# Attention inside a hybrid layer: two groups of heads in one accumulator, value blocks 48 columns wide

## The chip, the cores and the metric

One core of a Trainium2 chip runs the whole program. The time is that of the device in microseconds, the median of several executions. A profile is one further execution, recorded by the hardware profiler, with its own time.

## The reference, cut to what matters

The layer is a state-space block, a mixture-of-experts block (8 experts, two chosen for each token), the sparse attention below, and the same mixture of experts again. Each adds its result to the residual x, of 8 batches x 512 tokens x 128 channels, float32, and normalises its input first.

```
h, dh = 16, 8
mask = (j % 32 == 0) | (abs(i - j) <= 64)
q, k, v = split(x @ w_qkv + b_qkv)            # each [b, 16, 512, 8]
scores = where(mask, q @ k.T * dh ** -0.5, -inf)
out = softmax(scores) @ v                      # [b, 512, 128]
return out @ w_out + b_out
```

Only the attention is touched by the change.

## The kernel before, in words

Each engine has one hand-written program in order; semaphores tie them together. Stages follow each other as state space, experts, attention, experts, and some work of a neighbour is woven into each by hand.

**The attention stage** goes through the 8 batches b in steps (`att_step` on TensorE, VectorE and ScalarE). Step b on TensorE is `att_heads(b)`, `att_scores(b + 1)` and `att_max(b + 1)` (the row maxima of the next batch, which VectorE reduces in `att_maxima`), then the last `att_spread(b, 3)`, `att_project(b + 2)` and `att_out(b)`. The maxima are turned, split in three bf16 parts by ScalarE and GpSimd, and SyncE stores them by six transfers as extra rows of `qs`; `att_heads` waits for these. The same goes for the parts of q and k, stored and loaded over DRAM by 25 transfers (`stack`), a step ahead.

**Heads.** 16 heads of 8 channels, in G = 4 groups of R = 4. Scores are held with the keys on the partitions. `near(h)` makes those of the band for one head in one of two PSUM buffers, ScalarE takes the exponential into `pt`. `far(g)` makes those of the 16 strided keys for a group, 16 partitions a head at 32 r. `sums(g)` multiplies by the values: one product of 128 columns with `vs_` for the far keys, and 16 products (4 key tiles x 4 heads) with `va`, a block of 16 columns for a head: 8 values, a one for the softmax denominator in column 8, and zeros. Head r of the group writes 16 partitions from 32 r, so half of the accumulator (PSUM bank 6 or 7 by turns) is unused.

**Normalising.** For each group ScalarE copies the accumulator to `ots`, `att_spread` multiplies by a 0/1 matrix `den_pick` that puts each head's denominator on all its rows (bank 0), and VectorE's `att_normalise` takes the reciprocal (line 1889) and the product (line 1891) into `otn`. `att_out` adds, for each of 4 row tiles, the bias and four products with `wo_sb`, one a group (lines 1430 and 1433). `att_residual` adds the result to x.

On TensorE `sums(g)` for groups 0 to 2 stand behind head 5, 9 and 13, `att_spread` of groups 0 to 2 behind head 6, 10 and 14, and the last group's spread behind the maxima of the next batch. VectorE's step takes the normalisations 0 to 2 in turn, then `att_maxima(b + 1)`, normalisation 3, `att_inputs(b + 2)` (biases added to q, k and the values) and the residual.

**Woven in.** In step 0 VectorE adds the previous expert stage's results (`moe_finish`, in three parts), in steps 1 and 6 it makes the statistics, the variances and the normalised input for the second half of the attention and for the first half of the following expert stage: one part behind each of the normalisations 0, 1 and 2. ScalarE takes the square root of these variances ahead of head 10 (line 740). TensorE transposes these inputs inside `att_scores` of that step. Behind the residual of step 6 VectorE makes the routing of the expert stage, GpSimd then scatters the rows (32 indirect transfers, line 639), SyncE loads the down weights (line 466, behind the last residual) and then the blocks of sorted rows (line 432).

**Set-up.** GpSimd's `att_constants` and SyncE's `attention_loads` are done during the first expert stage, the latter in the middle of the queue of block loads and stores.

Of the kernel before, what the change touches and what calls it, by code (L numbers as in the profile page):

```python
# [5 lines left out]
def hybrid_layer_kernel(nc, x, w_in, b_in, w_gate, b_gate, conv_w, conv_b, a_log, d_skip, w_delta,  # L6
# [17 lines left out]
    ALU = mybir.AluOpType  # L24
# [11 lines left out]
    P = 128  # L36
# [47 lines left out]
    VA = 16  # L84
    SLOTS = 2 * R
# [3 lines left out]
    with ctx:  # L89
# [138 lines left out]
        wo_sb = tmp("wo_sb", [P, G, D])  # L228
# [3 lines left out]
        bv_all = tmp("bv_all", [P, NH, DH])  # L232
# [4 lines left out]
        va = tmp("va", [P, 2, TB, NH, VA])  # L237
# [9 lines left out]
        otn = tmp("otn", [P, G, L])  # L247
# [118 lines left out]
        def _(sp):  # L366
# [108 lines left out]
            def attention_loads():  # L475
# [4 lines left out]
                         (bv_all[:, :, :], bv.rearrange("(a h d) -> a h d", a=1, h=NH).to_broadcast([P, NH, DH])),  # L480
# [8 lines left out]
                for r in range(R):  # L489
                    sp.dma_start(wo_sb[32 * r:32 * r + DH, :, :],  # L490
                                 att_w_out.rearrange("(g r d) n -> r d g n", g=G, r=R)[r]).then_inc(a_wo, 16)
# [76 lines left out]
        def _(pool):  # L568
# [108 lines left out]
            def att_constants():  # L677
# [5 lines left out]
                nc.gpsimd.memset(va[:, :, :, :, DH:DH + 1], 1.0).then_inc(a_cst, 1)  # L683
                for r in range(R):
                    pool.wait_ge(a_cst, 5 + r)
                    nc.gpsimd.memset(vs_[32 * r:32 * r + KS_N, :, :, 32 * r + DH:32 * r + DH + 1], 1.0).then_inc(a_cst, 1)
                pool.wait_ge(a_cst, 5 + R)
# [45 lines left out]
        def _(act):  # L733
# [190 lines left out]
            def att_exps(b, p, at_head=None):  # L924
                def sums(g):
                    act.wait_ge(a_pv, NH * b + R * (g + 1))

                    if not (isinstance(b, int) and b == 0 and g < 2):
                        act.wait_ge(a_on, G * b + g - 1)
                    nc.scalar.activation(ots[:, g % 2, :], bank[6 + g % 2][:, :], ACT.Copy).then_inc(a_ot, 1)  # L930

                for h_ in range(NH):
# [82 lines left out]
        def _(pe):  # L1015
# [223 lines left out]
            def att_project_first(part):  # L1239
# [3 lines left out]
                if part == 0:  # L1243
                    pe.wait_ge(a_w, 16 * 9)
                    pe.wait_ge(a_cst, 10)
# [19 lines left out]
            def att_project(b, p):  # L1265
# [3 lines left out]
                if isinstance(b, int) and b == 1:  # L1269
                    pe.wait_ge(a_qf, 1)  # L1270
                elif not (isinstance(b, int) and b == 0):
                    pe.wait_ge(a_ot, G * (b - 1))
# [15 lines left out]
            def att_scores(b, p, k, between=None):  # L1288
# [5 lines left out]
                else:  # L1294
                    pe.wait_ge(a_ef, G * b)
                    pe.wait_ge(a_rd, G * b - 1)
# [40 lines left out]
            def att_heads(b, p, k, last, counts=None):  # L1337
# [38 lines left out]
                def sums(g):  # L1376
                    acc = bank[6 + g % 2]
                    if counts and g == 1:
# [4 lines left out]
                    if not (isinstance(b, int) and b == 0 and g < 2):  # L1383
# [655 lines left out]
```

## Time and profile before

| | us |
|---|---|
| median of 3 runs | 1916.42 |
| lowest and highest | 1910.38, 1927.8 |
| the profiled execution | 1927.25 |
| its span, first to last instruction | 1925.4 |

Busy over the span: TensorE's products 81%, its weight loads 42%, VectorE 58%, ScalarE 39%, GpSimd 35%. The mean granted clock of TensorE is 0.893 of full. The attention stage runs from about 975 to 1587 us. Busy shares are means over stages with different limits, so the parts below are read from stretches.

### The profile page before, as it was taken

What the parts mean: (1) busy time and instruction counts of PE and PEld (TensorE: products, weight loads), DVE (VectorE), ACT (ScalarE), POOL (GpSimd) and SP (SyncE); (2) the same over time, 40 slices, a digit from 0 to 9 for tenths busy, and PEclk for the clock granted to TensorE, in tenths of its full rate; (3) what the DMA queues carried; (4) which work ended last, traced back from release to release, by engine and by line L of the source; (5) the groups of instructions that cost most, each with busy time, mean ns of one, the idle gap of its engine ahead of it and who ended that gap; (6) DMA issues with size and microseconds to landing.
All of it is one profiled execution on the core that took longest, in us unless ns stands there. A gap on an engine that the chain in (4) does not pass through costs nothing. (4 is left out here: it accounts for less than half of the span.)

```text
span 1925.4 us, 25706 instructions
## 1 busy us (share of the span) xinstructions
PE 1558.0 (81%) x7892; PEld 803.9 (42%) x7917; DVE 1110.8 (58%) x1732; ACT 744.1 (39%) x1159; POOL 673.7 (35%) x473
## 2 busy tenths in 40 slices
PE   4768878878856579979979879889887887999990
PEld 2323323323323256656633324333432444665660
DVE  5688988988987535325356554564565443432341
ACT  3555445445532134435423324324323133443440
POOL 3665665565553803560052101110110060235006
PEclk9789989989977889989988979998998788999995
DMA  8211111111111112231322202202202012122113
GB/s 253 88 66 45 66 67 44 65 66 47 63 49 44 59 53 59 63 88 44 82 53 53 51 1 51 46 7 50 51 15 37 1 40 73 54 67 74 44 41 85
DMA packets 105195, 111.19 MB, mean 58 GB/s; under 512 B 17810, under 2 KB 96148, under 8 KB 100500
## 3 DMA queue, kind: packets, MB, share of 16 engines
q1 hardware_dynamic: 96916, 93.22, 17.0%
q0 software_dynamic: 8192, 16.79, 3.1%
q8 instruction: 57, 0.93, 0.2%
q14 instruction: 30, 0.25, 0.0%
HBM read 77.19 MB, written 32.37 MB: 57 GB/s over the span
## 5 line engine op out<-in xcount | busy, mean ns | idle before, releaser
L619 POOL TENSOR_TENSOR dbu<-u,wd_sb 128x1024 f32<-128x1024 f32 x128 | 301.0, 2354 | 163.0 <-DVE h L1624 161.0
L1122 PE MATMUL score<-hc,ident 128*128 128x512 f32 x512 | 287.0, 689 | 5.6 <-DVE gated L1603 5.6
L1766 DVE TENSOR_TENSOR hid<-sg,score 128x512 f32<-128x512 f32 x156 | 107.2, 687 | 301.9 <-PE score L1179 291.2
L1624 DVE TENSOR_TENSOR_SCAN h<-bank,dbu 128x512 f32<-128x512 f32 x176 | 208.8, 1209 | 41.0 <-POOL dbu L619 35.8
L1889 DVE RECIPROCAL otn<-bank 128x512 f32<-128x512 f32 x32 | 107.4, 3358 | 198.6 <-PE bank L1425 198.6
L841 ACT ACTIVATE bank<-dt,a_neg 128x512 f32<-128x512 f32 x176 | 120.9, 688 | 238.6 <-DVE h L1624 237.3
L1196 PEld LDWEIGHTS bank<-wd_sb,hidT 128*128 128x128 f32 x1248 | 153.0, 193 | 47.9 <-issue 47.6
L673 POOL DMA_INDIRECT xnT<-sorted_y,row x96 | 91.2, 950 | 228.0 <-DMA sorted_y<-y_sb 200.1
L1179 PE MATMUL bank<-wg_sb,xgT 128*128 x312 | 168.2, 622 | 2.5 <-ACT xgT L858 2.5
L1196 PE MATMUL bank<-wd_sb,hidT 128*128 x1248 | 166.7, 277 | 3.3 <-ACT hidT L872 3.3
L1179 PE MATMUL score<-wu_sb,xgT 128*128 x312 | 164.2, 608 | 0.0
L872 ACT ACTIVATE hidT<-score 128x512 f32<-128x512 f32 x156 | 93.0, 596 | 173.2 <-PE score L1187 172.0
L1113 PE MATMUL score<-bc,pick 96*128 96x512 bf16 x128 | 55.8, 436 | 127.2 <-DVE hc L1596 119.0
L707 POOL TENSOR_TENSOR qk_r<-qk_r,m_p 16x512 f32<-16x512 f32 x8 | 9.1, 1144 | 414.2 <-ACT m_p L920 414.2
L1596 DVE TENSOR_TENSOR hc<-h,score 128x1024 f32<-128x1024 f32 x128 | 153.0, 1195 | 0.7 <-PE score L1113 0.7
L1122 PEld LDWEIGHTS score<-hc,ident 128*128 128x128 f32 x512 | 112.1, 221 | 98.7 <-issue 92.7
L1875 DVE TENSOR_REDUCE mxw<-score 128x4 f32<-128x768 f32 (+1 forms) x128 | 132.0, 1084 | 22.1 <-PE score L1325 19.7
L639 POOL DMA_INDIRECT sorted_x<-xna_late,row x64 | 62.1, 971 | 167.8 <-DVE expert L1737 148.8
L865 ACT ACTIVATE sg<-bank 128x512 f32<-128x512 f32 x156 | 93.2, 597 | 48.9 <-PE bank L1179 48.8
L1187 PE MATMUL score<-ident,hid 128*128 128x128 f32 x624 | 99.4, 283 | 10.8 <-DVE hid L1766 10.6
L1319 PE MATMUL score<-consts_b,identb 128*128 128x512 bf16 x256 | 82.6, 407 | 31.1 <-DVE mxw L1875 30.7
L1113 PEld LDWEIGHTS score<-bc,pick 96*128 96x128 bf16 x128 | 12.7, 99 | 217.7 <-DVE hc L1596 201.7
(205 smaller groups left out, 2391.5 us busy)
## 6 DMA issues: line engine op xcount, KB each, us to landing
wd_sb<-b_rows SPq DMA_DIRECT2D x32, 1024.0 KB, 4.7
xg<-sorted_x SPq DMA_DIRECT2D x156, 64.0 KB
sorted_y<-y_sb SPq DMA_DIRECT2D x156, 64.0 KB
qk_parts<-qk_p SPq DMA_DIRECT2D x8, 768.0 KB, 3.7
qs<-qk_parts SPq DMA_DIRECT2D x96, 64.0 KB
ks<-qk_parts SPq DMA_DIRECT2D x96, 64.0 KB
sorted_x<-zeros SPq DMA_DIRECT2D x2, 2496.0 KB, 24.2
wd_sb<-in_L_ffn_Wdown_dram SPq DMA_DIRECT2D x2, 2048.0 KB, 8.0
```

The source lines that it names most:

```text
L619: nc.gpsimd.tensor_tensor(dbu[:, n % 2, :, :], u[:, p, :, :], b_sb[:, n % (2 * QUAD), None, :].to_broadcast([P, J, L]), ALU.mult).then_inc ...
L841: nc.scalar.activation(decay[i % DECAYS][:, :], dt[:, p, j, :], ACT.Exp, scale=a_neg[:, j, n:n + 1]).then_inc(s_da, 1)
L865: nc.scalar.activation(sg[:, p, :], bank[p][:, :], ACT.Silu).then_inc(s_sg, 1)
L1122: mm = nc.tensor.matmul(bank_y[j][:, :], ident[:, :], hc[:, q, j, :], start=(n == 0), stop=(n == NS - 1))
L1179: nc.tensor.matmul(out[:, None, :], xgT[:, p, :], w[:, ds(e, 1), :], start=True, stop=True).then_inc(done, 1)
L1187: mm = nc.tensor.transpose(bank[4][:, ts(ch, P)], hid[:, p, ts(ch, P)], ident[:, :])
L1196: mm = nc.tensor.matmul(bank[6][:, None, 0:P], hidT[:, p, ch, :], wd_sb[:, ds(e, 1), ch, :], start=(ch == 0), stop=(ch == HC - 1))
L1596: vec.tensor_tensor(hc[:, q, :, :], h[:, q, :, :], bank_c[:, None, :].to_broadcast([P, J, L]), ALU.mult).then_inc(s_hc, 1)
L1624: vec.tensor_tensor_scan(h[:, n % 2, j, :], decay[(J * n + j) % DECAYS][:, :], dbu[:, n % 2, j, :], 0.0, ALU.mult, ALU.add).then_inc(s_h, 1)
L1766: vec.tensor_tensor(hid[:, p, :], sg[:, p, :], bank[2 + p][:, :], ALU.mult).then_inc(s_hd, 1)
L1875: vec.tensor_reduce(mxw[:, qt, :, 2 * g:2 * g + 2], score[(G * qt + g) % 2][:, :, lo:hi].rearrange("p (z m) k -> p z m k", z=2), AX.X, ALU ...
L1889: vec.reciprocal(otn[:, g, :], bank[0][:, :]).then_inc(a_rd, 1)
```

## The change

Groups 0 and 1 (and 2 and 3) share one accumulator: in each strip of 32 partitions the first group's head has the lower 16, the second's the upper 16. The value block of a head in `va` gets 48 columns: for the even group of a pair the first 32 are read (values, then zeros), for the odd group the last 32 (zeros, then values). `sums` is still called once a group with the same 16 products; only the first group of a pair starts the accumulator. ScalarE's copy, the spread, the reciprocal, the product and the products with `wo_sb` come once a pair, twice a batch: the first spread stands behind head 11, the second where the fourth stood. On VectorE the woven-in parts now stand as: the first ahead of the first normalisation, the other two behind it. `wo_sb` is loaded by 8 transfers in place of 4, the value bias four times as wide, the adds of the values are twice as many, and there are more small constants.

```diff
+    PAIRS = G // 2
-        va = tmp("va", [P, 2, TB, NH, VA])
+        va = tmp("va", [P, 2, TB * PAIRS, R, 3 * VA])
...
+                wo = att_w_out.rearrange("(q e r d) n -> e r d q n", q=PAIRS, e=2, r=R)
+                for e in range(2):
+                    for r in range(R):
+                        at = 32 * r + VA * e
+                        sp.dma_start(wo_sb[at:at + DH, :, :], wo[e, r]).then_inc(a_wo, 16)
...
-                    if h_ >= R + 1 and (h_ - R - 1) % R == 0:
-                        sums((h_ - R - 1) // R)
-                sums(G - 1)
+                    if h_ == 2 * R + 1:
+                        sums(0)
+                sums(1)
...
-                    nc.tensor.matmul(acc[:, :], vs_[:, p, g, :], pts[:, g % 2, :], start=True, stop=False,
+                    nc.tensor.matmul(acc[:, :], vs_[:, p, g, :], pts[:, g % 2, :], start=(e == 0), stop=False,
...
-                            mm = nc.tensor.matmul(acc[32 * r:32 * r + VA, q0 + lo:q0 + hi], va[:, p, kt, h_, :],
+                            mm = nc.tensor.matmul(acc[32 * r:32 * r + 2 * VA, q0 + lo:q0 + hi],
+                                                  va[:, p, PAIRS * kt + q, r, VA * e:VA * (e + 2)],
...
-                    if h_ >= R + 2 and (h_ - R - 2) % R == 0:
-                        att_spread(b, (h_ - R - 2) // R, last)
+                    if h_ == 2 * R + 3:
+                        att_spread(b, 0, last)
...
-                    for g in range(G):
-                        mm = nc.tensor.matmul(bank[0][:, ts(t, P)], otn[:, g, ts(t, P)], wo_sb[:, g, :], start=False,
-                                              stop=(g == G - 1), skip_group_check=True)
+                    for q in range(PAIRS):
+                        mm = nc.tensor.matmul(bank[0][:, ts(t, P)], otn[:, q, ts(t, P)], wo_sb[:, q, :], start=False,
+                                              stop=(q == PAIRS - 1), skip_group_check=True)
...
+            def att_values(p, ps):
+                halves = lambda a: a.rearrange("p (m e r d) -> p e m r d", e=2, r=R, d=DH)
+                for e in range(2):
+                    at = 2 * VA * e
+                    vi = vec.tensor_tensor(va[:, p, :, :, at:at + DH], halves(ps[:, :])[:, e],
+                                           halves(bv_all.rearrange("p t h d -> p (t h d)"))[:, e], ALU.add)
+                return vi
...
-                for g in range(G - 1):
-                    att_normalise(b, g)
-
-                    if between:
-                        between[g]()
+                if between:
+                    between[0]()
+                att_normalise(b, 0)
+                if between:
+                    between[1]()
+                    between[2]()
                 att_maxima(b + 1)
-                att_normalise(b, G - 1)
+                att_normalise(b, 1)
```

## Rows read from the trace of the kernel before

**Rows 1.** Busy time by stretch: heads of step 3, whole steps 3 and 4.
```profile
core 0: us, PE busy (x) PEld busy (x) DVE busy (x) ACT busy (x) POOL busy (x), PEclk, DMA share, GB/s
1231.50:1263.90 32.40, 31.90 (x256) 12.82 (x259) 12.27 (x7) 18.53 (x23) 1.51 (x1) 1.00 0.36 74
...
1231.30:1297.20 65.90, 59.57 (x482) 25.69 (x483) 37.50 (x36) 23.61 (x30) 6.32 (x5) 0.97 0.18 38
1297.20:1372.80 75.60, 67.12 (x482) 27.27 (x485) 37.51 (x36) 23.71 (x30) 6.61 (x5) 0.86 0.16 33
```

**Rows 2.** Timeline of TensorE in steps 2 and 3: start, length, what.
```profile
1225.68 1.16 PE L1433 MATMUL bank<-wo_sb,otn 128*128 128x128 f32 x8
1226.76 0.48 PE L1430 MATMUL bank<-bo_row,ones_row 1*128 1x128 f32 x2
...
1239.74 1.71 PE L1394 MATMUL bank<-pt,va 128*16 128x192 f32 x32
...
1242.41 1.12 PE L1425 MATMUL bank<-ots,wd_sb 128*128 128x512 f32 x2
1243.37 0.59 PE L1364 MATMUL score<-consts_b,identb 128*128 128x512 bf16 x2
...
1263.90 1.13 PE L1301 MATMUL bank<-ks,qs 48*128 48x16 bf16 x64
```

**Rows 3.** Timeline of VectorE in the same steps.
```profile
1226.85 0.78 DVE L1859 TENSOR_TENSOR vs_<-score,bv_str 16x32 f32<-16x32 f32 x4
...
1265.07 1.29 DVE L1869 TENSOR_REDUCE mxs<-bank 128x32 f32<-128x512 f32 x2 [0.62 <-PE bank L1301]
```

**Rows 4.** Timeline of step 0 where the heads end, both engines.
```profile
1045.81 1.13 PE L1301 MATMUL bank<-ks,qs 48*128 48x16 bf16 x64
...
1048.63 1.28 DVE L1869 TENSOR_REDUCE mxs<-bank 128x32 f32<-128x512 f32 x2
```

**Rows 5.** Timeline of step 6: head 12, the maxima, the out-projection.
```profile
1467.99 1.03 PE L1364 MATMUL score<-consts_b,identb 128*128 128x512 bf16 x2 [6.25 <-ACT pt L943]
...
1482.41 1.13 PE L1301 MATMUL bank<-ks,qs 48*128 48x16 bf16 x64
...
1487.29 1.28 DVE L1869 TENSOR_REDUCE mxs<-bank 128x32 f32<-128x512 f32 x2
...
1525.45 2.08 PE L1433 MATMUL bank<-wo_sb,otn 128*128 128x128 f32 x8
```

**Rows 6.** Busy time by stretch: the woven-in transposes and router products of step 6.
```profile
1489.50:1507.00 17.50, 16.66 (x79) 9.76 (x80) 5.42 (x6) 2.39 (x4) 0.00 (x0) 0.60 0.00 0
```

**Rows 7.** Timeline at the end of the attention stage, all engines.
```profile
1587.66 0.37 SPq L466 DMA_DIRECT2D wd_sb<-in_L_ffn_Wdown_dram  x1
...
1589.78 0.97 POOL L639 DMA_INDIRECT sorted_x<-xna_early,row  x1 [0.30 <-issue]
...
1597.91 0.45 PE L1176 MATMUL score<-ident,xg 128*128 128x128 f32 x1 [11.00 <-DMA xg<-sorted_x]
```

**Rows 8.** The scatters (line 639), all 128: from issue to landing.
```profile
DMA to landing us min/median/max: 2.2/2.2/6.9
```

**Rows 9.** Timeline: transfers of the maxima, steps before 0 and 2; TensorE's start.
```profile
1000.12 4.17 SPq L529 DMA_DIRECT2D qs<-m_p  x6
...
1005.62 0.10 PEld L1348 LDWEIGHTS bank<-consts_b,identb 128*128 128x128 bf16 x1 [5.67 <-issue]
...
1223.41 4.05 SPq L529 DMA_DIRECT2D qs<-m_p  x6
```

**Rows 10.** Weight loads by line: duration in ns min/median/max, first and last start.
```profile
L1394 PEld LDWEIGHTS bank<-pt,va x512: 92/97/151, 1020.8 to 1563.7; 128*16 128x16 f32 x171
...
L1433 PEld LDWEIGHTS bank<-wo_sb,otn x256: 186/192/333, 1077.2 to 1586.3; 128*128 128x128 f32 x128
```

**Rows 11.** Timeline of the set-up in the first expert stage: GpSimd, SyncE, TensorE.
```profile
827.52 0.98 POOL L673 DMA_INDIRECT xnT<-sorted_y,row  x1 [25.49 <-DMA sorted_y<-y_sb]
...
845.60 1.36 SPq L490 DMA_DIRECT2D wo_sb<-in_L_attn_b_w_out_dram  x4
...
850.92 0.48 PE L1176 MATMUL score<-ident,xg 128*128 128x128 f32 x1 [5.05 <-DMA xg<-sorted_x]
```

More of the change, by code:

```diff
@@ L246, in hybrid_layer_kernel @@
         ots = tmp("ots", [P, 2, L])
-        otn = tmp("otn", [P, G, L])
+        otn = tmp("otn", [P, PAIRS, L])
         scr.close()
@@ L924, in att_exps, with sums @@
             def att_exps(b, p, at_head=None):
[L925 to L930, printed above, removed]
+                def sums(q):
+                    act.wait_ge(a_pv, NH * b + 2 * R * (q + 1))
+                    if not (isinstance(b, int) and b == 0):
+                        act.wait_ge(a_on, PAIRS * b + q - 1)
+                    nc.scalar.activation(ots[:, q, :], bank[6 + q][:, :], ACT.Copy).then_inc(a_ot, 1)
                 for h_ in range(NH):
@@ L1408, in att_heads, with att_spread @@
                         moe_counts(counts, 0)
-                    if h_ >= R + 2 and (h_ - R - 2) % R == 0:
-                        att_spread(b, (h_ - R - 2) // R, last)
+                    if h_ == 2 * R + 3:
+                        att_spread(b, 0, last)
                 sums(G - 1)
-            def att_spread(b, g, last):
-                pe.wait_ge(a_ot, G * b + g + 1)
-                if g == 0 and isinstance(b, int) and b == 0:
+            def att_spread(b, q, last):
+                pe.wait_ge(a_ot, PAIRS * b + q + 1)
+                if q == 0 and isinstance(b, int) and b == 0:
                     pe.wait_ge(a_ma, 1)
-                elif g == 0:
+                elif q == 0:
                     pe.wait_ge(a_res, b)
-                elif g == G - 1 and not last:
+                elif not last:
                     pe.wait_ge(a_ma, 3 * (b + 1) + 1)
                 else:
-                    pe.wait_ge(a_rd, G * b + g)
-                nc.tensor.matmul(bank[0][:, :], den_pick, ots[:, g % 2, :], start=True, stop=True).then_inc(a_dn, 1)
+                    pe.wait_ge(a_rd, PAIRS * b + q)
+                nc.tensor.matmul(bank[0][:, :], den_pick, ots[:, q, :], start=True, stop=True).then_inc(a_dn, 1)
             def att_out(b):
-                pe.wait_ge(a_on, G * (b + 1))
+                pe.wait_ge(a_on, PAIRS * (b + 1))
                 for t in range(TB):
@@ L1854, in att_inputs @@
                     dve.wait_ge(a_pv, NH * (b - 1))
-                vec.tensor_tensor(va[:, p, :, :, 0:DH], bank[2][:, :].rearrange("p (t h d) -> p t h d", t=TB, h=NH),
-                                  bv_all[:, None, :, :].to_broadcast([P, TB, NH, DH]), ALU.add)
-                for r in range(R):
-                    rows = slice(32 * r, 32 * r + KS_N)
-                    vi = vec.tensor_tensor(vs_[rows, p, :, 32 * r:32 * r + DH], bank[4][rows, 0:G * DH].rearrange("p (g d) -> p g d", g=G),
-                                           bv_str[rows, :, :], ALU.add)
-                vi.then_inc(a_va, 1)
+                att_values(p, bank[2])
+                att_far_values(p, bank[4]).then_inc(a_va, 1)
             def att_maxima(b):
@@ L1982, in _ @@
                         moe_route(stages[:k].count("moe"), 0)
-                    for g in range(G):
-                        att_normalise(B - 1, g)
+                    for q in range(PAIRS):
+                        att_normalise(B - 1, q)
                     att_residual(B - 1)
@@ L2020 @@
     neg = lambda seen: _np.where(seen, 0.0, -1.0e30)
-    spread = (p == 32 * (_np.arange(128)[None, :] // 32) + 8) * 1.0
+    spread = (p == 16 * (_np.arange(128)[None, :] // 16) + 8) * 1.0
     consts = _np.concatenate([neg(near | (c % 32 == 0)), neg(near | (p % 32 == 0)), neg(~covered), spread], axis=1)
```

73 lines of the change are left out of this document (39 added, 34 removed).

## Prediction

> **What bounds the kernel now.** I read first the busy time by stretch, over the attention stage from 975 to 1587 us, since the change touches only that. The stage goes in eight steps, one a batch; step b holds the heads of batch b, the score maxima of batch b + 1, the projection of b + 2 and the out-projection of b. In the heads of step 3 TensorE is busy 31.90 of 32.40 us [rows 1], so what leaves TensorE there leaves the span. Next the timeline of TensorE and VectorE at the joints. The maxima stretch behind it is VectorE's: the first reduction starts 1.17 us behind TensorE's start at 1263.90 [rows 2, 3], and TensorE waits for each next one. In the out-projection VectorE has nothing but the residual left, which waits for TensorE, so the stretch is TensorE's again. VectorE's reciprocals among the heads are covered in most steps. They aren't in steps 0, 1 and 6, where layer-norm or routing work is woven in: in step 0 the maxima start at 1048.63 while TensorE was there at 1045.81 [rows 4], in step 6 at 1487.29 against 1482.41 [rows 5]. The last step is not on the path: TensorE is done at about 1587 and stands 11.00 us until the first expert block arrives [rows 7], which waits for GpSimd's scatters, and those for the routing behind the residual of step 6.
>
> **The change, part by part.** The profiled execution took 1927.25 us for a span of 1925.4; the median of the three timed runs is 1916.42, so the profiled one is 10.8 slower. I sum the saving on the profile and take it from the median.
>
> (a) Spreads. Four a batch become two. Removing one gives 0.96 us, from the start of the spread at 1242.41 to the next product at 1243.37 [rows 2]: 1.92 a step. The head exponentials run behind TensorE with room, and the copy that the kept spread needs is finished a head before it.
>
> (b) Out-projection. Each of four row tiles has the bias product and then 8 records for four groups, 1.08 us from 1225.68 to 1226.76 [rows 2]. Half of them go: 0.54 x 4 = 2.2 us a step.
>
> (c) Value products. The number, the moving columns and the strips (32 partitions each) stay; the weight block goes from 16 to 32 columns and the result fills the strip. Such a group takes 1.71 us for 32 records [rows 2], which is four strips side by side: in turn they would need 6.7 (0.96 us for 1024 columns in the spread, 16 x 2 x 224 columns here). No row shows 32 columns in a strip. The load of 16 columns takes 97 ns and that of 128 columns of the same type 192 [rows 10]. Along that line 16 columns more cost 13 ns, 32 x 13 = 0.43 us a group if nothing covers it, 12 us over the 28 groups of steps 0 to 6. At 97 ns or so, 32 loads are 3.1 us inside a group of 1.71, so loads overlap each other and the products now. I take 0, as the nearest rows (16 columns, 97 ns, hidden) say, with 0 to 12 for the range; I see no gain in it.
> The Trainium skill ("TensorE: Matmul & The Clock Gate", LDWEIGHTS) has the load time as the number of columns over 1.2, so 13 ns for 16 and 27 ns for 32. By it a load would double. Its section on packing adds that loads overlap running products only in another row group, and here all four strips use the same rows. Taken together they would make the sum 12 us smaller. The 97 ns of the row doesn't agree with the first figure, nor the 1.71 us with the second.
>
> (d) Copies and normalising. Two ScalarE copies, two reciprocals and two products fewer a batch. In steps 2 to 5 they are off the path. In steps 0, 1 and 6 the third normalisation and what is woven behind it delay the maxima. With the change that work comes earlier (statistics ahead of the kept spread, the rest right behind it), so the maxima follow TensorE by 1.17 us. Step 0 gains 1048.63 - 1045.81 - 1.17 = 1.65; step 6 gains 1487.29 - 1482.41 - 1.17 = 3.7 [rows 3, 4, 5]. Step 1 repeats step 6 within 0.1 us: 3.7.
>
> (e) A loss in the same steps 1 and 6. ScalarE holds a square root ahead of head 10's exponential; it needs the variances, which VectorE now takes behind the first normalisation. Before, that was the second one, fed by the spread behind head 10; now it is fed by the spread behind head 11. A head is about 1.0 us (from the end of the value products at 1241.45 to the spread at 1242.41, [rows 2]), so TensorE's stall of 6.25 us [rows 5] ends 1.0 later against its own work, which eats the 0.96 of the first spread removed. Steps 1 and 6 keep one spread, not two. Behind the waiting ScalarE stand the exponentials of heads 10 and 11, and TensorE's head 12 behind those.
>
> (f) The clock. In step 6 the late maxima leave TensorE idle, and it then does the transposes and router products at 0.60 of the clock, 16.66 us busy in 17.5 [rows 6]. At full clock that would be 10 us; reductions and copies bound part of it, so of the 6.7 I take half, 3.5 (0 to 6.7). Steps 0 and 1 have the same drop with less work behind it: 1.5 each (0 to 3). In step 6 the out-projection is at half clock too, 2.08 us for 8 records [rows 5]: halving saves 4 x 1.0 = 4.1 in place of 2.2.
>
> (g) The last step. Its 1.9 + 4 us end before TensorE's idle and count nothing by themselves. But the 2 MB weight load that waits for the last residual is issued at 1587.66, just ahead of the last scatter at 1589.78, and TensorE's first block comes 8.1 us behind that scatter [rows 7]. Scatters land after 2.2 us as a rule and 6.9 at most [rows 8]. With the weight load 6 us earlier the last scatters should land nearer to 2.2: I take 3 (0 to 4).
>
> (h) Set-up. SyncE issues four more loads of the output weight, 0.34 us each by the 1.36 for four, in the queue ahead of a block load that TensorE already awaits for 5.05 us [rows 11]: 1.4. The value bias is loaded four times as wide (192 KB more): 1 more, 0 to 2. Taken: -2.4. GpSimd's larger memsets and its four or five small ones stand before a wait of 25.49 us and cost nothing [rows 11]; without that cover 2 us.
>
> (i) VectorE's value adds are twice as many: four of 0.78 us together become eight, and one of 512 columns becomes two of 256: +0.8 us a step [rows 3]. The out-projection hides it: adds end at 1227.6, heads start at 1231.1, and with the change about 1228.4 against 1229. If that cover went, it would be 0.3 a step. The maxima rows also must have landed. In step 0 they took 5.5 us from the first issue (1000.12) to the first load of weights (1005.62); in step 2 they were issued at 1223.41, so they land at 1228.9 [rows 9], just ahead of the new end of the out-projection. That is the next thing late; I take 0 (0 to 2.2 a step).
>
> Sum: steps 2 to 5, 4 x 4.1 = 16.4; step 0, 1.9 + 1.7 + 1.5 + 2.2 = 7.3; step 1, 0.9 + 3.7 + 1.5 + 2.2 = 8.3; step 6, 0.9 + 3.7 + 3.5 + 4.1 = 12.2; the tail 3; set-up -2.4. Together **44.8 us**. The profiled execution would come to 1882.5, the median to 1916.4 - 44.8 = **1871.6**, say 1871.
>
> **The rivals.**
> *Weight loads show* (10%). If (c) costs its full 12 us, 1883. For it: more columns do cost more [rows 10]. Against: loads are covered now.
> *The maxima's transfers take the place of the out-projection* (8%). All of (b) in steps 0 to 5 would be lost, 13 us: 1884. For it: the slack computed in (i) is 0 to 1 us. Against: steps 3 to 5 have more.
> *The clock at the heads' start* (13%). Steps 3 and 4 do the same work in 65.90 and 75.60 us, at 0.97 and 0.86 of the clock [rows 1]. A step whose heads begin at half clock costs 9.7 more. With a shorter dense stretch ahead of the heads, three more steps could be like step 4: 29 us, 1900. The other way it is as possible: step 4 may start warm, 1862.
> *Strips no longer side by side* (5%), the case that ends slower. If a full 32-column block kept its neighbours from running, each group would take 6.7 in place of 1.71: 5.0 x 28 = 140 us, less 45, so +95: 2011. It beats the gain from 1.6 us a group up (45 / 28). For it: no row has four full strips. Against: strips start 32 partitions apart, and the wider result stays inside its own.
> The Trainium skill ("TensorEngine Tiling (Array Packing)", Available Configurations) has strips of 32 columns as units of their own, which speaks against this rival; that is not in its chance.
> *The change does less than it says* (3%): the pair's second group waits for the first at the accumulator and what is removed comes back as idle time: 1916. Against: the two groups follow on the same engine, with no reader between them.
> The forecast itself has 58%, and 3% is left for what I haven't thought of.
>
> **How the numbers follow.** The forecast's own terms move by (f) 0 to 12.7 against 6.5 taken, (g) and (h) by 2 each, so 1862 to 1883. To hold 8 in 10 the range takes in the weight loads, the transfers and most of the clock case on both sides: 1853 to 1900. About 1% (19 us) is what a measurement of this kernel can tell from no change. Below 1897: the forecast, the first two rivals, most of the clock case: 0.88. Within 1%: the rest of the clock case and the change that does less: 0.07. Slower: 0.05.
>
> **What would show it.** In the trace after: 32 records of the spread in place of 64, 16 reciprocals in place of 32; heads of a steady step about 1.9 us shorter; out-projection 3.9 us in place of 6.0; value groups still 1.71 (2.1 would be the first rival, over 6 the fourth); the maxima of steps 0, 1 and 6 starting 1.2 us behind TensorE; the stall at head 12 near 7.2 us in steps 1 and 6; the idle before the first expert block longer than 11 us; no idle for the maxima rows at the heads' start above 0.5 us. I am wrong if steady steps shorten by less than 3 us, or if the clock of the steps moves more than the work does.

## The result, and the profile after

| | before | after |
|---|---|---|
| median of 5 executions, us | 1921.20 | 1896.91 |
| lowest and highest | 1910.38, 1927.80 | 1895.25, 1912.66 |
| the profiled execution | 1927.25 | 1912.66 |
| its span | 1925.4 | 1910.5 |

The ratio after to before is 0.9897, with a 95% interval of 0.9848 to 0.9946: 20 us faster by the ratio, 24 by the medians, where the forecast was 45. It lies inside the range that was given, near its slow end, and is about half of the saving that was forecast. The profiled execution after was the slowest of its five, 16 us above their median; experiment 5 therefore profiles the same kernel once more.

Most of what the forecast priced is there. The page of the profile after has half the reciprocals, each as long as ever:

```profile
L1905 DVE RECIPROCAL otn<-bank 128x512 f32<-128x512 f32 x16 | 53.7, 3358 | 208.2 <-PE bank L1434 208.2
```

The value products' weight block is wider (a load of 32 columns takes 110 ns, one of 16 took 97 in [rows 10]), and a group of 32 records takes 1.72 us, where it took 1.71 [rows 2]:

```profile
L1402 PEld LDWEIGHTS bank<-pt,va x512: 106/110/178, 1026.4 to 1553.4; 128*32 128x32 f32 x171
...
1388.45 1.72 PE L1402 MATMUL bank<-wd_sb,va 128*32 128x192 f32 x32
```

The timelines of TensorE and VectorE show that the maxima follow TensorE by 1.24 us in step 0 and 1.23 in step 6 (against 2.8 and 4.9 in [rows 4, 5]), and that the stall at head 12 of step 1 has grown to 7.27, as step (e) said. The first fence is TensorE, the second VectorE:

```profile
1049.79 1.13 PE L1308 MATMUL bank<-ks,qs 48*128 48x16 bf16 x64
...
1110.64 1.04 PE L1371 MATMUL score<-consts_b,identb 128*128 128x512 bf16 x2 [7.27 <-ACT pt L950]
...
1477.32 1.13 PE L1308 MATMUL bank<-ks,qs 48*128 48x16 bf16 x64
```

```profile
1051.03 1.29 DVE L1885 TENSOR_REDUCE mxs<-bank 128x32 f32<-128x512 f32 x2 [1.25 <-PE bank L1308]
...
1478.55 1.29 DVE L1885 TENSOR_REDUCE mxs<-bank 128x32 f32<-128x512 f32 x2 [12.47 <-PE bank L1308]
```

What the forecast did not have is in the busy time by stretch: the heads of steps 2 and 5 first, then whole steps 2 to 6 (start and end, length, busy time of each engine, granted clock of TensorE, share of the DMA engines, GB/s):

```profile
1157.40:1195.90 38.50, 38.05 (x251) 14.00 (x253) 4.47 (x3) 17.70 (x22) 2.12 (x1) 0.77 0.32 62
1372.50:1403.30 30.80, 30.19 (x251) 12.39 (x255) 4.74 (x3) 18.18 (x22) 2.37 (x2) 1.00 0.35 77
...
1157.40:1229.40 72.00, 64.69 (x461) 25.33 (x464) 29.71 (x38) 22.70 (x29) 6.54 (x4) 0.83 0.18 34
1229.40:1302.20 72.80, 65.09 (x462) 25.63 (x465) 30.30 (x38) 22.70 (x29) 7.32 (x5) 0.83 0.17 34
1302.20:1372.50 70.30, 64.39 (x461) 25.38 (x464) 29.07 (x36) 21.57 (x27) 5.51 (x4) 0.83 0.20 35
1372.50:1435.30 62.80, 56.11 (x465) 23.56 (x468) 29.77 (x38) 22.20 (x28) 6.61 (x5) 0.97 0.18 39
1435.30:1519.90 84.60, 66.53 (x493) 29.66 (x496) 35.96 (x75) 25.46 (x33) 4.59 (x4) 0.82 0.16 29
```

Step 5 shows what the change gives: 62.80 us. Steps 2 and 3 do the same work in 72.00 and 72.80, at 0.83 of the clock. Their heads take 38.5 us in place of 30.8. Steps 2 to 5 together take 277.9 us (1157.4 to 1435.3); before they took 273.8 (1165.9 to 1439.7), and the forecast had them 16.4 shorter. The timeline shows where the clock falls, in the out-projection just ahead of them: the four records of the first row tile take 0.71 us, those of the last 1.22, and the heads begin with products of 1.03 in place of 0.60:

```profile
1151.90 0.48 PE L1439 MATMUL bank<-bo_row,ones_row 1*128 1x128 f32 x2 [1.34 <-DVE otn L1907]
1152.32 0.71 PE L1442 MATMUL bank<-wo_sb,otn 128*128 128x128 f32 x4
1152.96 0.48 PE L1439 MATMUL bank<-bo_row,ones_row 1*128 1x128 f32 x2
...
1155.87 1.22 PE L1442 MATMUL bank<-wo_sb,otn 128*128 128x128 f32 x4
...
1158.00 1.03 PE L1371 MATMUL score<-consts_b,identb 128*128 128x512 bf16 x2
```

The second thing is the set-up. The timeline of SyncE in the first expert stage, and TensorE's first product behind it:

```profile
840.29 0.47 SPq L487 DMA_DIRECT2D bv_all<-in_L_attn_b_b_qkv_dram  x1
...
841.35 6.41 SPq L487 DMA_DIRECT2D bv_str<-in_L_attn_b_b_qkv_dram  x4
847.81 2.72 SPq L494 DMA_DIRECT2D wo_sb<-in_L_attn_b_w_out_dram  x8
...
854.48 0.47 PE L1183 MATMUL score<-ident,xg 128*128 128x128 f32 x1 [10.87 <-DMA xg<-sorted_x]
```

The eight weight loads cost the 1.36 us more that were forecast against [rows 11]. But the four small loads behind the wide value bias take 6.41 us, where they took 2.02 in the kernel before, and TensorE's wait for the block behind the list is 10.87 us against 5.05 [rows 11]. From the first load of the list to the start of step 0 it is 172.8 us (839.03 to 1011.8); before it was 164.9 (841.3 to 1006.2). That is 7.9 lost, where 2.4 was the forecast. (By the clock of the span step 0 is 5.6 later, since the list began 2.3 sooner.)

### The profile page after: what moved, and what is told of

Its sections match the earlier page's. It is cut to its first block and busy times, and to the rows that moved or that the text cites. A ratio compares the mean times of both kernels' runs of the same rounds, so it can differ in the third digit from the quotient of the medians.

```text
span 1910.5 us, 25335 instructions
## 1 busy us (share of the span) xinstructions
PE 1539.3 (81%) x7732; PEld 783.0 (41%) x7757; DVE 1051.9 (55%) x1740; ACT 734.1 (38%) x1143; POOL 673.8 (35%) x478
## 5 line engine op out<-in xcount | busy, mean ns | idle before, releaser
L1905 DVE RECIPROCAL otn<-bank 128x512 f32<-128x512 f32 x16 | 53.7, 3358 | 208.2 <-PE bank L1434 208.2
L1371 PE MATMUL score<-consts_b,identb 128*128 128x512 bf16 x256 | 92.2, 448 | 14.9 <-ACT pt L950 14.9
```

## The experiments

"Cold" is short for a step whose heads begin at half clock, "warm" for one whose heads begin at full clock. All ratios are to the kernel before on the same chip. The first four shared its runs, so did the next four, and experiments 9 to 11.

**1. The set-up loads one at a time.**

```diff
-                    ahead = {1: attention_loads, STACK_AT: lambda: stack_store(0, 0)}
+                    ahead = {STACK_AT: lambda: stack_store(0, 0)}
+                    for i in range(9 + 2 * R):
+                        ahead[1 + i] = lambda i=i: attention_loads(i)
```

> The changed kernel with one edit: the 17 set-up loads of the attention (nine of biases, weights and constants, eight of the output weight) are issued one behind each expert block 1 to 17 instead of all behind block 1. Theory (set-up queue): the 10.9 us in which TensorE waits for a block there disappears nearly whole, so 9 to 11 us faster than the changed kernel (1896.9), about 1887. Rival (the wider bias load itself loads the transfer engines wherever it stands, or the wait moves to the next blocks): at most 3 us faster, 1894 to 1897.

Measured: 1889.99 us (0.986, 0.981 to 0.991), 7 below the changed kernel and between the two expectations. Step 0 starts at 1008.2, so 3.6 came back. Of steps 0 to 6 only 0 and 4 are cold in its profile. The wide load still stalls: the block's load was issued at 852.40 and nothing is issued for 10 us.

```profile
848.71 0.43 SPq L489 DMA_DIRECT2D bv_all<-in_L_attn_b_b_qkv_dram  x1
...
852.40 0.43 SPq L433 DMA_DIRECT2D xg<-sorted_x  x1
862.39 0.34 SPq L438 DMA_DIRECT2D sorted_y<-y_sb  x1
```

**2. A longer out-projection.**

```diff
                 for t in range(TB):
+                    for q in range(PAIRS):
+                        nc.tensor.matmul(bank[0][:, ts(t, P)], otn[:, q, ts(t, P)], wo_sb[:, q, :], start=True, stop=True, ...)
```

> The changed kernel with the out-projection padded: for each row tile the two products with the output weight are also made ahead of the bias product and overwritten by it, so TensorE does again as many dense products there as before the change. Theory (clock): with the longer dense stretch the heads of steps 2 and 3 start at full clock again; the padding costs 2.2 us in each of 7 steps on the path (17 us) and gives back about 10 us for each of two or three steps, so the total stays within 10 us of the changed kernel, 1887 to 1907, and the trace shows steps 2 and 3 at a granted clock of 0.95 or more and 66 us each. Rival (the clock of a step is chance and has nothing to do with the length of that stretch): 17 us slower than the changed kernel, about 1914, with half-clock heads as often as in it.

Measured: 1910.4 us (0.9936, 0.9907 to 0.9965), slower than the 1887 to 1907 of the theory. Steps 2, 3 and 5 begin at full clock with heads of 30.6 us, step 1 too; 4 is cold. The out-projection takes 6.3 us in place of 4.3, so the work added costs more than the clock gives back.

**3. TensorE's waits filled with products without use.**

```diff
+            def att_fill(n):
+                for _ in range(n):
+                    nc.tensor.matmul(bank[6][:, 0:P], ident[:, :], wqkv_sb[:, 0:P], start=True, stop=True, ...)
             def att_max(b, p, fill=0):
+                att_fill(fill)
                 pe.wait_ge(a_mn, b + 1)
```

> The changed kernel with six products of 128x128 (0.27 us each) that nobody reads put where TensorE waits in steps 0 and 2 to 5: four ahead of the wait for the negated maxima and two ahead of the spread behind them. Theory (clock, set by the idle time just ahead of the projection): steps 2 and 3 (72 and 71 us) and perhaps 4 come down to about 62, 20 to 30 us faster than the changed kernel, 1867 to 1877. Rival (idle time there doesn't set the clock of the heads): no faster, up to 3 us slower, 1897 to 1900.

Measured: 1911.12 us (0.995, 0.9916 to 0.9985), slower than the changed kernel. The projection now runs at full clock in steps 0 and 2 to 5, and behind it the clock falls in the out-projection in all of them but step 3. The heads of step 3 take 38.0, those of 1 and 6 50.1 and 48.8 (41.0 and 42.0 in the profile after).

**4. The kernel before with half of its out-projection** (the products of groups 2 and 3 are left out, so half of the heads are missing from the output).

```diff
-                    for g in range(G):
+                    for g in range(G // 2):
```

> The kernel before with half of the out-projection's products left out (groups 2 and 3 aren't added, so the output lacks half of the heads); nothing else is changed. Linear sum, as in the prediction: 2.2 us less in steps 0 to 5 and 4.1 in step 6, 17 us faster than before (1921), about 1904. Clock theory: one to three more steps begin their heads at half clock, 10 us each, so the time is 1904 to 1935, between 17 us faster and 13 slower than before, and the trace shows at least one of steps 1, 2, 3 or 5 about 8 us longer instead of 2.2 shorter.

Measured: 1911.74 us (0.9984, 0.9951 to 1.0018; the runs of before had 1920.99). The stretch falls from 6.2 to 4.4 us as (b) needs it, and steps 1 to 5 all begin at full clock. So a short out-projection does not make the next step cold where the projection ahead of it is already slowed: all six projections of this profile ran at 0.71 to 0.81 of the clock. The cold starts of the changed kernel stand behind projections at full clock (see below), a case that this profile does not have. Four records fewer a tile in steps 0 to 6 are some 14 us by the stretches (1.8 in six steps, 3.4 in step 6), and the ratio gives 3 (up to 9 by its interval; the medians give 9). Its times spread over 21 us; what took the rest isn't seen in the one profiled execution.

**5. The changed kernel once more.**

> The changed kernel itself, once more: its first profiled execution was the slowest of its five, 16 us over their median. Theory 1 (its steady steps that begin at half clock are an accident of the execution): in another execution one or none of steps 2, 3 and 5 begins its heads at half clock, the profiled span lies 8 us lower for each such step that is gone, and the median of the times stays at 1896 to 1900. Theory 2 (the shorter out-projection puts the fall there for good): steps 2 and 3 begin at half clock again (heads 38 instead of 31 us), the out-projection before them runs at 1.22 us a tile in its last tiles, and the span is 1905 to 1912 again. In both, the set-up figures repeat: step 0 begins at 1011 to 1012, and the first block's product after the loads has waited about 10.9 us.

Measured: 1897.24 us (0.9879, 0.9852 to 0.9905), profiled at 1901.60. Steps 2 and 3 begin at full clock this time; step 1 has the fall, in the 5.4 us of step 0's out-projection at 0.76, and its heads take 49.7 us in place of 41.0:

```profile
1081.90:1131.60 49.70, 42.43 (x256) 14.96 (x257) 13.02 (x52) 20.21 (x24) 2.08 (x1) 0.69 0.24 48
```

So which steps are cold is settled anew in each execution (theory 1), but in the changed kernel some usually are.

**6. The narrow value bias** (the bias of three of four tiles is left out: zeros stand there).

```diff
-                         (bv_all.rearrange("p t h d -> p t (h d)"), ... .to_broadcast([P, TB, D])),
+                         (bv_all[:, 0, :, :].rearrange("p h d -> p (h d)"), ... .to_broadcast([P, D])),
...
+                nc.gpsimd.memset(bv_all[:, 1:, :, :], 0.0).then_inc(a_cst, 1)
```

> The changed kernel, but the value bias is loaded once per head instead of four times side by side, and the three other copies are set to zero by GpSimd; the value bias is so left out for three of the four tiles of a batch. Theory: the wide load holds the queue; the load behind it, which took 6.41 us to issue against 2.02 before, comes back to about 2.0, SyncE is through its list 4.4 us sooner, the block's product waits 6.5 instead of 10.9 us, and step 0 starts near 1007.5 instead of 1011.8: the kernel is 4 us faster than the changed one, near 1892. Rival: the four more loads of the out-projection's weights (8 x 1.36 us and 1.36 each) cost most of the 5.6 us; then step 0 starts at 1010.5 or later, and the gain is 1 to 1.5 us.

Measured: 1889.83 us (0.984, 0.9814 to 0.9866). The four loads behind the bias are back at 1.86 us, TensorE waits 5.54, and step 0 starts at 1004.4, earlier than was expected:

```profile
840.34 1.86 SPq L487 DMA_DIRECT2D bv_str<-in_L_attn_b_b_qkv_dram  x4
```

From the first load to step 0 it is 166.3 us (838.1 to 1004.4). Of the 7.9 lost the wide load is 6.5; the four loads more are the 1.4 left.

**7. The products for queries and keys ahead of the wait for the maxima** (on top of experiment 1).

```diff
+                if project:
+                    att_project_qk(b + 2, p)
                 att_max(b + 1, 1 - p)
                 att_spread(b, 1, False)
                 if project:
-                    att_project(b + 2, p)
+                    att_project_v(b + 2, p)
```

> The changed kernel with its set-up loads spread over the expert blocks (as in e1_setup), and the two products of the projection that give queries and keys moved ahead of TensorE's wait for the maxima, so that real work stands in that wait (1.7 us idle in each of steps 0 to 5). By the wait alone: the two products take 0.95 us each at full clock and vanish in the wait, what is left of the projection (some 4.8 us) just covers the reciprocal and product of VectorE (4.1 us with its start), and steps 0 to 5 get 1.5 to 1.7 us shorter: 9 to 10 us faster than e1_setup, near 1881. Rival, from e3_fill: with the wait filled, the projection runs at full clock, the fall to half clock comes in the out-projection or at the heads, and two or three more steps begin cold at 7 to 9 us each: same as e1_setup or up to 15 us slower, with the heads of steps 1, 3 or 5 at 38 us or more.

Measured: 1917.8 us (0.998, 0.9949 to 1.0012), 28 slower than experiment 1. Two things, in TensorE's timeline of step 2:

```profile
1226.52 1.05 PE L1296 MATMUL score<-wqkv_sb,xt 128*128 128x128 f32 x8
1227.51 0.29 PE L1300 MATMUL score<-wqkv_sb,xt 128*16 128x32 f32 x8
1230.86 0.66 PE L1448 MATMUL bank<-bo_row,ones_row 1*128 1x128 f32 x2 [3.06 <-DVE otn L1918]
1231.45 1.22 PE L1451 MATMUL bank<-wo_sb,otn 128*128 128x128 f32 x4
```

First, the wait moved: what is left of the projection is 1.3 us, not the 4.8 of the expectation, so the reciprocal and the product of VectorE stand bare and TensorE waits 3.06 for them. Second, the clock: the out-projection is now at half clock (1.22 us for four records; 0.50 to 0.55 over those of steps 0 to 3 and 5, 0.66 in step 4), and so are the heads' starts of steps 2, 3 and 5; step 1 takes 50.4 us for its heads. Step 4 begins at half clock too, but its clock is back after 2.6 us.

**8. The kernel before with its set-up loads one at a time** (the edit of experiment 1, 13 loads).

> The kernel before with its 13 set-up loads issued one behind each of 13 expert blocks, as in e1_setup. It says what the attention's part of the change gives when the set-up is out of it. Theory: the spread list brings the kernel before 2 to 4 us (its block's product waited 5.05 us behind the list), so 1917 to 1919 against 1921, and e1_setup stays 27 to 30 us below it. Rival: the gain of e1_setup over the changed kernel (about 7 us, where the start of step 0 moved only 3.6) came mostly from the clock of its steady steps, and the kernel before gets nothing from it: within 2 us of 1921.

Measured: 1909.11 us (0.9936, 0.9909 to 0.9964), 10 faster than before, more than expected. Step 0 starts at 999.0. The same edit gives the changed kernel 7, since its wide load stays; so between the two with loads spread (1909.1 and 1890.0) lie 19 us. The profile of this kernel has steps 1 to 5 at full clock, 4 too.

**9. The changed kernel with both repairs of the set-up, complete.**

```diff
+                pool.wait_ge(a_cst, 7 + 2 * R)
+                nc.gpsimd.tensor_copy(bv_all[:, 1:, :, :]..., bv_all[:, 0:1, :, :]....to_broadcast([P, TB - 1, D])).then_inc(a_cst, 1)
```

> The changed kernel with both repairs of its set-up and nothing left out: the 17 loads stand one behind each of 17 expert blocks (as in e1_setup), and the value bias is loaded in its old width and copied three times side by side by GpSimd, behind its copy of the constants. Theory: the wide load alone held the queue (in e1_setup the block's load behind it is followed by 10 us without an issue), so step 0 starts 8 to 10 us sooner than in e1_setup, at 999 to 1001, and the kernel takes 1881 to 1884. Rival: GpSimd's copy or the four more loads of the output weights take that place; then step 0 starts at 1005 or later and the time is 1886 or more.

Measured: 1887.11 us (1878.85 to 1897.09; 0.9846, 0.9808 to 0.9885). Step 0 starts at 1000.1, as expected, 8.1 sooner than in experiment 1. The copy takes 0.51 us beside other work. The profiled execution was the fastest of its six, 1878.85; the median is 3 above the top of what was expected, and the slowest is 18 above the profiled one.

**10. Two float32 products ahead of the heads.**

```diff
             def att_step(b, p, k, project=True, between=None):
+                if p == 0 and project:
+                    pe.wait_ge(a_qf, b + 2)
+                    for _ in range(2):
+                        nc.tensor.matmul(bank[6][:, :], wqkv_sb[:, 0:D], xt[:, 1 - p, :], start=True, stop=True)
                 att_heads(b, p, k, False)
```

> e9_narrow_setup, and two float32 products of 128x512 into a free bank ahead of the heads of steps 0, 2 and 4, whose result is not used. If float32 products side by side bring the clock back where the heads' bfloat16 products leave it down, the heads of steps 0 and 4 run at 0.97 or more after 3.7 us of these products at half clock and take 31 instead of 38 us, a gain of 3 us each, against 1.9 us lost in step 2 where it begins warm: 2 to 5 us faster than e9_narrow_setup. Rival: what keeps the heads cold is the clock's own pace after a fall, not what TensorE does; then the heads of steps 0 and 4 stay at 38 us and the kernel is 8 to 10 us slower than e9_narrow_setup.

Measured: 1879.84 us (0.9785, 0.9746 to 0.9825; one execution, at 1901.39, is not in the ratio). Steps 2 and 4 begin warm with heads of 30.6 us. Step 0's stay at 38.7: the products end at 990.6 and the heads begin at 995.92, behind an idle 5.32.

**11. One padding product a tile** (experiment 9 with half of the padding of experiment 2).

> e9_narrow_setup with the out-projection one product of 128x128 longer per tile (overwritten, 0.24 us each at full clock, some 1 us a step, 8 us in all with step 7 and step 6 at half clock). It is half of what e2_pad_out added, where no steady step began at half clock. If the length of the out-projection itself decides where the fall comes, the projections run at 0.6, and steps 1, 2, 3 and 5 begin at full clock in this kernel's profile too; its times lie 8 us over e9_narrow_setup with less spread between executions. Rival: the place of the fall is chance in each execution; then steps of this kernel begin at half clock as often as in the changed kernel (one or two of steps 1, 2, 3, 5).

Measured: 1885.44 us (0.9825, 0.9791 to 0.986), no slower than experiment 9. Steps 1, 2, 3 and 5 begin at full clock, 4 doesn't. But the projections of steps 0, 1 and 3 ran at full clock as well, and behind those of 0 and 1 no fall came before the heads either, so the first theory's way (the fall moves into the projection) is not what its profile shows. The expected cost of 8 us doesn't show either.

**12. The two products in the loop alone.**

```diff
-                if p == 0 and project:
+                if p == 0 and not isinstance(b, int):
```

> e10_burst without the two products of step 0, which stood 5.3 us ahead of that step's heads, with an idle TensorE between, and did not warm them. Theory (the products hold the clock up only where the heads follow them at once): steps 2 and 4 begin at full clock with heads of 30.6 us, step 0's heads take 38 us as ever, and the time is that of e10_burst, 1877 to 1883. Rival: the median of e10_burst was luck in which steps fell; then this one lies at 1887, the median of e9_narrow_setup.

Measured: **1879.01 us** (1874.59 to 1881.89; 0.9767, 0.9736 to 0.9798), the best of the study: 43 below the kernel before, 18 below the change, with nothing left out. Ahead of step 4 the loop's turn leaves TensorE idle for 1.38 us; then the products run at half clock (3.54 us for what takes 1.88 at full), and the heads at full:

```profile
1275.13 3.54 PE L1457 MATMUL bank<-xt,wqkv_sb 128*128 128x512 f32 x4 [1.38 <-issue]
...
1279.16 0.60 PE L1377 MATMUL score<-consts_b,identb 128*128 128x512 bf16 x2
```

In this profile the clock also fell in the out-projection of step 1 (5.2 us at 0.79, as ahead of the cold step 2 of the profile after). There the two products stand between the fall and the heads of step 2, which take 30.9 us, not 38.5:

```profile
1142.71 1.22 PE L1448 MATMUL bank<-wo_sb,otn 128*128 128x128 f32 x4
1143.73 3.62 PE L1457 MATMUL bank<-xt,wqkv_sb 128*128 128x512 f32 x4
...
1148.26 0.76 PE L1377 MATMUL score<-consts_b,identb 128*128 128x512 bf16 x2
```

The start of step 4 in experiment 9, without the two products:

```profile
1274.10 0.62 PE L1365 MATMUL bank<-qs,ks 51*16 51x512 bf16 x4 [1.47 <-issue]
1274.66 1.03 PE L1377 MATMUL score<-consts_b,identb 128*128 128x512 bf16 x2
```

Steps 0 to 6 take 492.8 us in this profile and 491.6 in that of experiment 9: there the products cost about what they save. The profile of experiment 9 is its fastest execution, 8 us below its median; the 8 us between the two medians lie in executions that no profile shows.

## Where the prediction was right and where it was wrong

For the sizes, two profiles with the set-up out of the way and few cold steps are best: experiment 8 (before) and experiment 9 (after), whole steps 0, 1, 2, 4 and 6 of each. Steps 3 and 5, not shown, took 67.70 and 66.40 us before, 64.70 and 62.60 after.

```profile
999.00:1076.00 77.00, 69.95 (x489) 27.36 (x488) 46.19 (x68) 23.71 (x30) 20.90 (x21) 0.83 0.22 46
1076.00:1159.30 83.30, 67.96 (x505) 29.05 (x504) 46.00 (x86) 28.54 (x37) 7.07 (x5) 0.86 0.15 30
1159.30:1225.00 65.70, 60.22 (x485) 25.68 (x484) 37.38 (x36) 23.60 (x30) 5.85 (x5) 0.97 0.20 38
...
1292.70:1358.70 66.00, 60.24 (x486) 25.68 (x485) 36.82 (x35) 23.60 (x30) 5.02 (x5) 0.97 0.16 38
...
1425.10:1523.40 98.30, 78.85 (x517) 36.77 (x516) 44.11 (x79) 26.08 (x34) 3.98 (x3) 0.74 0.14 25
```

```profile
1000.10:1071.00 70.90, 65.05 (x461) 25.70 (x464) 36.30 (x63) 21.93 (x28) 19.18 (x19) 0.83 0.22 50
1071.00:1146.70 75.70, 62.41 (x477) 26.46 (x480) 38.38 (x87) 26.87 (x35) 6.42 (x4) 0.89 0.14 33
1146.70:1209.40 62.70, 56.10 (x461) 23.52 (x464) 29.65 (x37) 22.28 (x28) 6.42 (x5) 0.97 0.23 40
...
1274.10:1344.60 70.50, 64.56 (x461) 25.44 (x464) 29.07 (x36) 21.57 (x27) 6.23 (x4) 0.83 0.21 35
...
1407.20:1491.70 84.50, 66.42 (x493) 29.69 (x496) 36.01 (x75) 25.47 (x33) 4.61 (x4) 0.82 0.17 29
```

Step by step, forecast and (measured): step 0 7.3 (6.1), step 1 8.3 (7.6), steps 2, 3 and 5 4.1 each (3.0, 3.0, 3.8), step 6 12.2 (13.8). Step 4 is warm before and cold after here; with the 63.2 us that a warm one takes in experiments 10 and 12 it gains 2.8. In like clock that is 40.1 us for the seven steps, where 44.2 was forecast.

- (a) Spreads: half of them, and the heads fell from 32.4 to 30.8. 1.6 a step, forecast 1.92. Right in kind, a little dear.
- (b) Out-projection: 6.2 to 4.5 us, 1.7 a step, forecast 2.2. Four records take 0.64 us (1152.32 to 1152.96 in the lines above), not half of the 1.08 of eight [rows 2].
- (c) Value products: right. The load took 110 ns for 32 columns, as the line between 16 and 128 columns gave it, and the group did not get longer. The rival that costs 12 us and the one that costs 140 are out.
- (d), (e) Maxima and the stall of ScalarE: both as forecast, with the numbers above.
- (f) The clock of the woven-in part: right. The transposes and router products of step 6 took 6.9 us at full clock (1482.4 to 1489.3), where they had taken 9.8 at 0.67 (1492.3 to 1502.1). Between the two profiles of the result step 6 went from 96.4 to 84.6 us, 11.8 for 12.2 forecast; the 13.8 above comes from experiment 8, where the step was slower than before (98.3 us at 0.74 against 96.4 at 0.80).
- (g) The tail: 3 forecast, -1.4 measured. From the start of step 7 to the first expert block it is 63.2 us after (1519.9 to 1583.15), against 61.8 before (1536.1 to 1597.91 in [rows 7]). The step priced is there: the block comes 7.1 us behind the last scatter (1576.03) in place of 8.1, and 4.4 to 5.1 us behind it in experiments 1, 7, 9 and 12, where the weight load is issued 5.7 to 6.8 us ahead of that scatter (3.0 in the profile after, 2.1 before). What was put at nothing is step 7 itself. Its first heads are on the path: VectorE's routing waits for an exponential that ScalarE has queued behind theirs and for a product among them. They ran at half clock, the two waits took 2.64 and 1.25 us where the first had taken 0.92 and the second nothing, and the first scatter came 16.5 us behind the start of step 7 in place of 13.4. VectorE before and after:

```profile
1541.52 0.17 DVE L1695 TENSOR_SCALAR top<-top 128x16 f32<-128x16 f32 x1 [0.92 <-ACT top L753]
```

```profile
1527.06 0.17 DVE L1704 TENSOR_SCALAR top<-top 128x16 f32<-128x16 f32 x1 [2.64 <-ACT top L760]
...
1528.98 0.42 DVE L1710 COPY counts<-bank 128x256 f32<-128x256 f32 x1 [1.25 <-PE bank L1069]
```

In experiment 12 the clock of step 7 up to its out-projection was 0.95 (0.97 before, 0.80 after). There the first scatter comes after 13.4 us and the block after 57.5, so that the tail is 4.3 us shorter than before. Why step 7 kept its clock there and not in the other profiles with the change is open.
- (h) Set-up: mis-sized, -2.4 forecast and -7.9 measured. The load's own bytes were priced, not what it does to the queue behind it; experiments 6 and 9 show it.
- (i) VectorE's adds and the maxima's rows: nothing seen, as forecast; the heads start at most 0.4 us behind the out-projection, but for the loop's turn. (The heads of step 3 started at 1231.5 before [rows 1], not at 1231.1; nothing hangs on it.)

The step that failed is the sum of "steps 2 to 5, 4 x 4.1", made as if every heads' stretch kept the clock of the profile before; the case of cold steps stood beside it as a rival with 13%. In the profile after, steps 2 and 3 got 6.4 and 5.0 us longer instead of 4.1 shorter, the sign by which the prediction had called itself wrong. A cold steady step costs 7.7 us in its heads (38.5 against 30.8) and step 1 loses 8.7. Of the 20 starts of steps 1, 2, 3 and 5 in the five profiles that have the changed kernel's loop untouched (the change, 5, 6, 1 and 9), four were cold, and step 4 was cold in all five (in experiment 5 its clock fell 1.7 us behind the start). Of the 12 such starts in three profiles with the loop of before (before, 4 and 8) none was, and step 4 was cold in one of three. Three steps of 29 us, as the rival had it, is too much; one to two steps is what there is.

In the two profiled executions the account closes. By the forecast the span would be 44.8 us shorter, 1880.6; it is 1910.5, so 29.9 are missing. Of these 19.6 are in steps 2 and 3, 2.7 in steps 0, 1, 4, 5 and 6, 4.4 in the tail, and 3.2 in the start of step 0 (5.6 later, where 2.4 was forecast). Two thirds of the miss are two cold steps, and most of the tail's part is the clock of step 7.

The account by medians is rougher: 45 forecast, less 4.1 for the sizes of the steps, less 5.5 for the set-up (7.9 in place of 2.4), less 3 to 4 for the tail, leaves about 32. Measured are 20 to 24, and the 8 to 12 between are one or two cold steps. That last term is a remainder.

**What is shown and what isn't.** Shown: the clock falls in the out-projection, and the heads behind it run at half clock for some 17 of their 38 us (13.9 at 0.50 and then 24.1 at 0.94 in the lines at the end). Filling TensorE's waits ahead of that makes it happen more often: six of the eight starts of steps 1, 2, 3 and 5 in experiments 3 and 7 are cold, though one of the six costs only 1 us of heads. Dense products right ahead of the heads cure it, in step 4 of 10 and 12 and in step 2 of 12, and two products with an idle gap behind them don't.

What separates cold starts from warm ones is the clock of the projection ahead. Of the 20 starts above, the sixteen warm ones have the projection at 0.60 to 0.79 of the clock and the out-projection at 1.00; the four cold ones have the projection at 1.00 and the out-projection at 0.76 to 0.79. With a longer out-projection the same projection at full clock was followed by no fall: step 1 of the kernel before, step 5 of experiment 8, steps 0, 1 and 3 of experiment 11 (behind step 3 it came only in the loop's turn, and step 4 is cold). Projection and out-projection of step 1, after and then before:

```profile
1147.50:1150.60 3.10, 3.06 (x21) 1.81 (x19) 2.84 (x1) 0.63 (x1) 2.02 (x2) 1.00 0.00 0
1151.90:1157.10 5.20, 5.19 (x24) 3.89 (x25) 2.87 (x12) 1.67 (x2) 2.12 (x1) 0.79 0.05 11
```

```profile
1155.30:1158.40 3.10, 3.03 (x21) 1.80 (x19) 2.86 (x1) 0.63 (x1) 1.99 (x2) 1.00 0.02 5
1159.60:1165.80 6.20, 6.08 (x40) 5.06 (x41) 2.60 (x9) 2.11 (x2) 2.52 (x2) 1.00 0.03 7
```

A projection at full clock is about as rare in both kernels, 4 of 30 in the five profiles and 2 of 18 in the three. Not shown: that the shorter out-projection is the cause. These are five cases of each kind found in profiles, not made on purpose (the fifth with a fall is step 1 of experiment 12), and in step 3 of experiment 3 a projection at full clock and a short out-projection were followed by a warm step. Experiments 2 and 4 can't decide it, since none of their projections ran at full clock. Why a projection keeps full clock in one step and not in the next is open too.

## What to carry to other kernels

When a stretch of dense products gets shorter, look at what clock the stretch behind it begins with, and price one step at half clock beside the saving; a few products without use just ahead of the sparse stretch can be cheaper than the fall. Filling a wait isn't always a gain: look for what the moved work was covering. A set-up load that is made wider is paid by whatever stands behind it in its queue, so load it narrow and copy it on an idle engine, or put it where nothing is queued behind.

## What the runs showed of the hardware

- The clock stayed down in the heads although TensorE did not pause. In experiment 9's step 4 the first 13.90 us, bfloat16 products, were busy for 13.90 at 0.50, the next 24.1 us, with the float32 value products in them, at 0.94:

```profile
1274.10:1288.00 13.90, 13.90 (x47) 4.17 (x47) 0.00 (x0) 6.70 (x8) 1.99 (x1) 0.50 0.47 100
1288.00:1312.10 24.10, 23.70 (x206) 9.74 (x208) 4.05 (x2) 10.85 (x13) 0.00 (x0) 0.94 0.34 43
```

The Trainium skill ("TensorE: Matmul & The Clock Gate", the section on the HAM clock gate) has it that the throttled clock is the state at rest and that activity releases it. The first of these rows, busy throughout at 0.50, does not bear that out; the float32 products ahead of the heads in experiment 12 do.

- The granted clock of a projection matters little. When it is full TensorE waits for VectorE's reciprocal (1.34 us in the lines of the out-projection). In the profile after, the stretch from the turned maxima to the out-projection takes 6.7 us at full clock in step 2 (1217.1 to 1223.75) and 8.1 at 0.58 in step 3 (1287.8 to 1295.96). Where the fall comes in the out-projection instead, the heads behind it take 7.7 us more.
- A transfer that spreads one row of 512 values over 128 partitions delayed the issue of those behind it by 4.4 us (6.41 against 2.02), and one of 128 values did not.
